# The tokens of expert slots: indirect scatters to DRAM and index loads replaced by fp32 products of two matrices (one block of gated cross-attention and an 8-expert layer, Trainium2)

## The chip, the cores and the metric

One core of one Trainium2 chip. The metric is device time in microseconds (us). The core's engines run their own queues and meet at semaphores: PE (TensorE), DVE (VectorE), ACT (ScalarE), POOL (GpSimd) and SP (SyncE, which here only issues DMAs).

## What is computed

```python
# x, ctx: (32, 64, 128); 16 heads of 8; 8 experts, 128 -> 512 -> 128; everything fp32
x = x + tanh(g_xattn) * cross_attention(layernorm(x), ctx, mask)
h = layernorm(x).reshape(-1, 128)              # 2048 tokens
gates = softmax(h @ w_red @ normalised(wg).T)  # 8 experts
e = argmax(gates)                              # one expert for each token
y = gelu(h @ w1[e] + b1[e]) @ w2[e] + b2[e]
x = x + tanh(g_ffn) * y * gates[e]
```

## The kernel before, in words

The 2048 tokens are 16 tiles of 128 rows (NT = 16). Two stages follow one another.

The attention stage runs 26 steps, `base` from -4 to 21; in a step every engine works on another tile (tile(k) is tile base + k). For the tile of the step TensorE makes the scores (L920, L931), VectorE their maxima and differences (`row_max` L733, `under_max` L739), ScalarE the exponentials; a step later TensorE transposes the probabilities (L940) and weighs the values (L976); VectorE divides (`recip` L686, `o_sb` L704) and adds the residue (L694). Two layer norms run in each step: statistics on VectorE, the root on GpSimd (L395, L399), the normalised rows on VectorE (`x2n` L790 for the second norm, `xn_sb` L796 for the first one of a coming tile). GpSimd also spreads the keys of the coming tile (`k_st` L408) and adds the attention's bias to x (L446). The order on each engine is that of the program text.

Routing belongs to the same steps, four to six of them behind a tile's scores. TensorE transposes x2n (L970) and makes the 8 logits (L996). VectorE finds the largest and writes `onehot` (L749 to L778). TensorE ranks the tile's tokens within their expert (L1032, L1033: `before_bf` counts earlier tokens of the tile, `seen` those of earlier tiles). Expert e owns the slots e * 2048 onwards; a token's slot is its expert's start plus its rank: `slot_prod`, L749, with the sum in `slot_f`, and `slot` by L784. GpSimd copies the tile's token numbers (L469) and scatters them with an indirect DMA into `token_of_slot` in DRAM (L473), which a DMA has filled with the number 2048 ("no token") in step 0 (L434, L435). `slot` and `token` have four buffers; a tile waits for the scatter of two tiles before (L467, L782), and the last two have buffers of their own.

Behind the last step TensorE counts each expert's tokens (L1049 to L1051), and VectorE writes the plan (L814 to L825): for each of the 23 expert tiles (NM) its expert and the slot at which its 128 slots begin. GpSimd clears the eight gather buffers `tok` meanwhile (L478). TensorE runs 66 products that nobody reads, to be warm (L877, `keep_warm`).

The expert stage has 23 tiles. SP waits for all scatters and for the stored rows, reads a tile's slot from the plan and loads its 128 token numbers (`idx`, L362, L363), eight buffers ahead. GpSimd gathers the tokens' rows (`tok`, L492) seven tiles ahead and scatters the finished rows (`res`) to the output (L485): per tile first the scatter of tile j, then the gather of tile j + 7. VectorE copies the expert's first weights (`w1_now`, L834, behind a register load of the expert's number), copies idx to `out_idx` (L839), and writes `res` (L848). TensorE transposes (L1075), multiplies by w1 (L1067) and w2 (L1086); ScalarE copies and applies gelu (L587, L595).

## Time and profile before

| | us |
|---|---|
| median of 3 runs | 229.27 (228.06 to 230.61) |
| the profiled execution | 228.89 |
| its span | 227.2 |
| busy in the span: PE, DVE, POOL, ACT | 175.7, 130.8, 125.3, 103.8 |

The span runs from the first to the last record of the profile; what lies around it is in the time but not in the profile. Times within the span are counted from its start. A record names the engine, the line of the kernel, and result <- operands; "xN" says how many instructions a row holds, and brackets give the idle time of the engine ahead of it with what ended it. Busy shares of a whole span mix both stages; what a change is worth is read from the stage that it touches.

### The profile page before, as it was taken

The numbers are of one execution on the slowest core, as the hardware profiler recorded it, in microseconds if no ns is written. First come the engines' busy times: TensorE is split into PE (matmuls) and PEld (weight loads), VectorE is DVE, ScalarE is ACT, GpSimd is POOL, SyncE is SP. The second block draws the span as 40 slices with busy tenths as digits, with TensorE's granted clock in tenths as the row PEclk, the third lists the DMA queues.
The fourth block names the chain that finished last, engine by engine and source line by source line (L and its number), as shares of the span: only waits on it lengthen the run. The fifth ranks groups of instructions, "written<-read, shape, count | busy, mean of one in ns | idle before, by whom it ended". The sixth has DMA issues, their size and how long they took to land.

```text
span 227.2 us, 5018 instructions
## 1 busy us (share of the span) xinstructions
PE 175.7 (77%) x1430; PEld 140.8 (62%) x1430; DVE 130.8 (58%) x541; ACT 103.8 (46%) x329; POOL 125.3 (55%) x214
## 2 busy tenths in 40 slices
PE   0886999999996999999988630260599999999760
PEld 0652567788764778767767420350499999878650
DVE  2526387888996999999888834700124343423210
ACT  2332356677663677666545213000155565554420
POOL 5537633555277455676643543601757777777760
PEclk9999999999999999999999855587589999999997
DMA  3161022222035333433327110000322221220000
GB/s 102 33 171 50 4 59 61 62 70 72 23 78 66 82 55 71 61 77 70 71 23 122 47 37 16 12 0 0 89 69 59 63 63 44 72 56 22 27 19 0
DMA packets 18771, 12.37 MB, mean 54 GB/s; under 512 B 7180, under 2 KB 15889, under 8 KB 18744
## 3 DMA queue, kind: packets, MB, share of 16 engines
q1 hardware_dynamic: 15928, 8.58, 17.9%
q0 software_dynamic: 2384, 3.27, 5.4%
q8 instruction: 12, 0.20, 0.5%
q14 instruction: 15, 0.12, 0.4%
q10 hardware_dynamic: 432, 0.20, 0.3%
HBM read 9.70 MB, written 3.72 MB: 59 GB/s over the span
## 4 chain that ended last, share of the span: by engine, by line
PE 41%; DVE 17%; issue 13%; DMA 12%; POOL 5%; another core or an unknown queue 1%; ACT 1%; POOLq 1%; SPq 0%; DVEq 0%
PE ps_O L976 9%; DMA token_of_slot<-token,slot 9%; PE ps_PT L1086 5%; PE ps_S L931 5%; PE ps_T L1067 4%; DVE under_max L739 4%; DVE row_max L733 4%; POOL out_dram L485 3%; PE ps_QKV L1067 3%; PE ps_PT L940 3%; DMA tok<-token_rows,idx 3%; DVE o_sb L704 2%; PE ps_M L992 2%; PE ps_T L996 2%; DVE recip L686 1%
## 5 line engine op out<-in xcount | busy, mean ns | idle before, releaser
L976 PE MATMUL ps_O<-v_st,probsT 128*128 128x108 f32 x256 | 37.1, 279 | 0.7 <-ACT probsT L517 0.7
L517 ACT COPY probsT<-ps_PT 128x512 f32<-128x512 f32 x32 | 18.6, 586 | 35.0 <-PE ps_PT L940 35.0
L976 PEld LDWEIGHTS ps_O<-v_st,probsT 128*128 128x128 f32 x256 | 32.6, 193 | 2.3 <-ACT probsT L517 1.7
L492 POOL DMA_INDIRECT tok<-token_rows,idx x23 | 23.7, 1031 | 18.5 <-DMA idx<-token_of_slot 12.4
L473 POOL DMA_INDIRECT token_of_slot<-token,slot x16 | 16.6, 1035 | 28.7 <-issue 24.8
L485 POOL DMA_INDIRECT out_dram<-res,out_idx x23 | 23.7, 1031 | 9.9 <-issue 6.1
L587 ACT COPY tokT<-ps_S 128x128 f32<-128x128 f32 x23 | 6.1, 265 | 44.6 <-PE ps_S L1075 44.6
L1086 PE MATMUL ps_PT<-w_sb,hidT 128*128 x184 | 25.1, 279 | 1.0 <-issue 0.8
L931 PE MATMUL ps_S<-k_st,qT 32*64 32x256 f32 x256 | 23.0, 432 | 3.1 <-remote 1.8
L733 DVE TENSOR_REDUCE row_max<-ps_S 128x8 f32<-128x512 f32 x32 | 20.6, 686 | 7.1 <-PE ps_S L931 6.7
L1086 PEld LDWEIGHTS ps_PT<-w_sb,hidT 128*128 128x128 f32 x184 | 22.4, 191 | 2.3 <-issue 2.0
L834 DVE COPY w_now<-w_sb 128x516 f32 x23 | 10.7, 465 | 18.0 <-issue 14.0
L940 PE MATMUL ps_PT<-ident,probs 128*128 128x128 f32 x128 | 20.6, 286 | 0.0
L848 DVE SCALAR_TENSOR_TENSOR res<-ps_PT,tok 128x128 f32<-128x128 f32 x23 | 8.1, 351 | 21.6 <-PE ps_PT L1088 20.8
L739 DVE TENSOR_TENSOR under_max<-ps_S,row_max 128x512 f32<-128x512 f32 x32 | 20.4, 679 | 0.0
L395 POOL TENSOR_SCALAR veps<-mv 128x1 f32<-128x1 f32 x32 | 6.1, 190 | 24.6 <-DVE mv L721 13.3
L399 POOL TENSOR_TENSOR rstd<-veps,minus_half 128x1 f32<-128x1 f32 x32 | 17.8, 557 | 2.7
L408 POOL TENSOR_TENSOR k_st<-kT,own_head 128x512 f32<-128x512 f32 x16 | 16.8, 1048 | 4.4 <-ACT qT L532 3.9
L940 PEld LDWEIGHTS ps_PT<-ident,probs 128*128 128x128 f32 x128 | 14.8, 147 | 6.1 <-issue 6.1
L550 ACT ACTIVATE probs<-under_max 128x1024 f32<-128x1024 f32 x16 | 16.9, 1059 | 1.8 <-DVE under_max L739 1.8
L931 PEld LDWEIGHTS ps_S<-k_st,qT 32*64 32x64 f32 x256 | 7.0, 138 | 15.2 <-PE ps_S L931 8.9
L1067 PE MATMUL ps_T<-tokT,w_now 128*128 128x128 f32 x96 | 14.8, 300 | 0.4 <-ACT tokT L587 0.4
(154 smaller groups left out, 368.8 us busy)
## 6 DMA issues: line engine op xcount, KB each, us to landing
w_sb<-in_w_b_dram SPq DMA_DIRECT2D x8, 258.0 KB, 3.0
w_sb<-in_w_dram SPq DMA_DIRECT2D x8, 256.0 KB, 3.4
token_rows<-x_all SPq DMA_DIRECT2D x16, 66.0 KB, 3.6
cT<-in_ctx_T_dram SPq DMA_DIRECT2D x16, 64.0 KB, 2.1
token_rows<-x2n SPq DMA_DIRECT2D x16, 64.0 KB, 4.7
x_all<-in_x_dram SPq DMA_DIRECT2D x1, 768.0 KB, 5.2
idx<-token_of_slot SPq DMA_DIRECT2D x23, 0.5 KB, 2.0
tok<-token_rows,idx POOLq DMA_INDIRECT x23, 2.9
```

The lines of the kernel that those rows point to most:

```text
L399: nc.gpsimd.tensor_tensor(rstd[:], veps[:], minus_half[:], ALU.pow).then_inc(rstd_done, 1)
L485: nc.gpsimd.indirect_dma_start(out_rows, bass.IndirectOffsetOnAxis(ap=out_idx[j.of(RING)][:, 0:1], axis=0), res[j.of(4)][:], None, bounds_ ...
L492: nc.gpsimd.indirect_dma_start(tok[j.of(RING)][:], None, rows_dram, bass.IndirectOffsetOnAxis(ap=idx[j.of(RING)][:, 0:1], axis=0), bounds_ ...
L517: nc.scalar.copy(probsT[:, cols], ps_PT[:, cols]).then_inc(PT_read, 1)
L550: nc.scalar.activation(probs[:], under_max[:], ACT.Exp).then_inc(probs_ready, 1)
L733: nc.vector.reduce_max(row_max[:, half * HP:half * HP + HP], ps_S[:, half * 512:half * 512 + 512].rearrange("p (h k) -> p h k", k=S), AX_X ...
L739: nc.vector.tensor_tensor(under_max[:, half * 512:half * 512 + 512].rearrange("p (h k) -> p h k", k=S), ps_S[:, half * 512:half * 512 + 51 ...
L931: ins = nc.tensor.matmul(ps_S[b * S:b * S + S, first:first + HG * S], qT[t.of(2)][rows, b * S:b * S + S], k_st[t.of(2)][rows, b * HG * S:( ...
L940: ins = nc.tensor.transpose(ps_PT[:, r * P:r * P + P], probs[:, r * P:r * P + P], ident[:])
L976: ins = nc.tensor.matmul(ps_O[:, r * VW:(r + REPEATS) * VW], probsT[:, r * P:r * P + P], v_st[:, tp.n, r * VW:r * VW + VW].unsqueeze(1).to ...
L1067: ins = nc.tensor.matmul(ps_H[j.of(2)][:, cols], w1_now[j.of(2)][:, cols], tokT[j.of(2)][:], start=True, stop=True)
L1086: nc.tensor.matmul(ps_Y[j.of(2)], hidT[j.of(2)][:, c * P:c * P + P], w2_sb[:, bass.ds(e, 1), c, :].rearrange("p o d -> p (o d)"), start=(c ...
```

## The change

The table in DRAM goes, with its clearing, the 16 scatters into it and the 23 loads from it. A slot number is now split in two: its chunk of 128 slots (128 chunks in all) and its place in the chunk. VectorE finds the chunk by rounding (`chunk_up`, `chunk_rows`); for this a third, one-row product takes 63.5 from each rank. GpSimd writes two 128 x 128 matrices for each tile: `place_hot`, 1 where a token's place is the column's, and `chunk_token`, the token's number less 2048 where its chunk is the column's. The product of the two, summed over the 16 tiles in one fp32 accumulator on TensorE (`list_tokens`), has at [place, chunk] the token of that slot less 2048. VectorE adds 2048 (`slot_token`) ahead of the plan, and takes a tile's indices as one column of it, with a register load of the chunk and a copy (`find_idx`): six ahead of the expert steps, the others in them. The products are issued in five of the last steps (`TABLE_TILES`). The memsets of `tok` move from behind the attention stage to step 0; `out_idx` goes, since all indices stay in `idx`.

```diff
+        CHUNKS = E * BIN // P
+        ROUND = 1.5 * (1 << 23)
...
+        TABLE_TILES = {NT + 1: range(0, 6), NT + 2: range(6, 12), NT + 3: range(12, 14), NT + 4: range(14, 15), NT + 5: range(15, NT)}
...
@@ SP, behind the attention steps
-            for p in range(2):
-                sp.wait_ge(scattered[p], NT // 2 * 16)
-                sp.wait_ge(x2n_stored[p], NT // 2 * 16)
-            sp.wait_ge(x2_stored, NT * 16)
-            sp.wait_ge(rows_planned, 1)
-
-            def token_numbers(step):
-                j = step.tile(0)
-                if j:
-                    if j.follows(RING):
-                        sp.wait_ge(idx_kept, j.n - RING + 1)
-                    row = sp.value_load(plan[0:1, 1, bass.ds(j.n, 1)], min_val=0, max_val=E * BIN + (NM - NT - 1) * P)
-                    sp.dma_start(idx[j.of(RING)][:], table_dram[bass.ds(row, P), :]).then_inc(idx_in[j.of(RING)], 16)
...
@@ GpSimd, setup_rest (step 0)
-                then(pool.memset(no_token[:], TOKENS))
-                pool.dma_start(table_dram.rearrange("(p c) o -> p (c o)", p=P), no_token[:]).then_inc(table_clear, 16)
+                nc.gpsimd.iota(chunk_int[:], pattern=[[1, CHUNKS]], base=int(ROUND), channel_multiplier=0).then_inc(iotas_ready, 1)
+                nc.gpsimd.iota(place_int[:], pattern=[[1, P]], base=0, channel_multiplier=0).then_inc(iotas_ready, 1)
+                pool.memset(slot_offset[:], -63.5).then_inc(slot_offset_ready, 1)
+                for i in range(RING):
+                    pool.memset(tok[i][:], 0.0).then_inc(tok_clear, 1)
@@ GpSimd, attention step, tile(-6)
-                    if 2 <= t.n < NT - 2:
-                        pool.wait_ge(scattered[t.of(2)], t.turn(2) * 16)
-                    nc.gpsimd.tensor_copy(token[own(t.n)][:], token_ids[:, bass.ds(t.n, 1)]).then_inc(token_ready, 1)
-                    pool.wait_ge(token_ready, t.n + 1)
-                    pool.wait_ge(slot_ready, t.n + 1)
-                    pool.wait_ge(table_clear, 16)
-                    nc.gpsimd.indirect_dma_start(table_dram, bass.IndirectOffsetOnAxis(ap=slot[own(t.n)][:, 0:1], axis=0),
-                                                 token[own(t.n)][:, 0:1], None).then_inc(scattered[t.of(2)], 16)
+                    pool.wait_ge(rows_found, t.n + 1)
+                    nc.gpsimd.tensor_scalar(place_hot[:, t.n, :], place_row[:], chunk_rows[:, 0:1], slot_f[:, 0:1],
+                                            ALU.add, ALU.is_equal).then_inc(place_ready, 1)
+                    nc.gpsimd.tensor_scalar(chunk_token[:, t.n, :], chunk_row[:], chunk_up[:, 0:1], token_under[:, t.n:t.n + 1],
+                                            ALU.is_equal, ALU.mult).then_inc(index_ready, 1)
...
@@ GpSimd, behind the attention steps: the memsets of tok go, the waits for stored rows come
-            for i in range(RING):
-                pool.memset(tok[i][:], 0.0).then_inc(tok_clear, 1)
             pool.wait_ge(tok_clear, RING)
+            for p in range(2):
+                pool.wait_ge(x2n_stored[p], NT // 2 * 16)
+            pool.wait_ge(x2_stored, NT * 16)
...
-                    pool.wait_ge(idx_in[j.of(RING)], (j.turn(RING) + 1) * 16)
+                    pool.wait_ge(idx_ready, j.n + 1)
...
@@ VectorE, setup_routing (step 1)
+                nc.vector.tensor_copy(chunk_row[:], chunk_int[:])
+                nc.vector.tensor_scalar(place_row[:], place_int[:], -63.5, None, ALU.add)
+                nc.vector.tensor_copy(token_under[:], token_ids[:])
+                nc.vector.memset(slot_token[:, CHUNKS:], TOKENS)
...
@@ VectorE, attention step: behind slot_prod, logits and seen; behind top; the slot's cast goes
+                if tr:
+                    dve.wait_ge(slot_summed, tr.n + 1)
+                    nc.vector.tensor_scalar(chunk_up[:], slot_f[:], 1.0 / P, ROUND, ALU.mult, ALU.add).then_inc(chunk_found, 1)
...
+                if tr:
+                    dve.wait_ge(chunk_found, tr.n + 1)
+                    nc.vector.tensor_scalar(chunk_rows[:], chunk_up[:], ROUND, float(P), ALU.subtract, ALU.mult).then_inc(rows_found, 1)
...
-                if tr:
-                    dve.wait_ge(slot_summed, tr.n + 1)
-                    if 2 <= tr.n < NT - 2:
-                        dve.wait_ge(scattered[tr.of(2)], tr.turn(2) * 16)
-                    nc.vector.tensor_copy(slot[own(tr.n)][:], slot_f[:]).then_inc(slot_ready, 1)
...
@@ VectorE, behind the attention steps and count_done
+            dve.wait_ge(table_done, NT)
+            nc.vector.tensor_scalar(slot_token[:, 0:CHUNKS], ps_S[:, 512:512 + CHUNKS], float(TOKENS), None, ALU.add).then_inc(table_read, 1)
...
+            def find_idx(j):
+                chunk = dve.value_load(plan[0:1, 1, j.n:j.n + 1], min_val=0, max_val=CHUNKS + NM - NT - 1)
+                nc.vector.tensor_copy(idx[:, j.n:j.n + 1], slot_token[:, bass.ds(chunk, 1)]).then_inc(idx_ready, 1)
...
@@ VectorE, expert step, in place of the copy to out_idx
+                if step.tile(GATHER_AHEAD):
+                    find_idx(step.tile(GATHER_AHEAD))
...
+            for n in range(GATHER_AHEAD - 1):
+                find_idx(Tile(n))
...
@@ TensorE
+            def list_tokens(tiles):
+
+                for n in tiles:
+                    pe.wait_ge(place_ready, n + 1)
+                    pe.wait_ge(index_ready, n + 1)
+                    if n == 0:
+                        pe.wait_ge(shifted, 2 * NT)
+                    nc.tensor.matmul(ps_S[:, 512:512 + CHUNKS], place_hot[:, n, :], chunk_token[:, n, :], start=n == 0, stop=n == NT - 1,
+                                     skip_group_check=True).then_inc(table_done, 1)
...
-                    nc.tensor.matmul(ps_T[:, RANK:RANK + E], ones_bf[:], seen[:], start=False, stop=True).then_inc(rank_done, 1)
+                    nc.tensor.matmul(ps_T[:, RANK:RANK + E], ones_bf[:], seen[:], start=False, stop=False)
+                    nc.tensor.matmul(ps_T[:, RANK:RANK + E], ones_bf[0:1, :], slot_offset[:], start=False, stop=True).then_inc(rank_done, 1)
+                if step.base in TABLE_TILES:
+                    list_tokens(TABLE_TILES[step.base])
```

## Rows read from the trace of the kernel before

**Rows 1.** The chain that ended last, in order of time: start, length, what.
```profile
14.11 0.43 PE ps_QKV L892 x2
...
130.00 8.87 DMA token_of_slot<-token,slot
...
142.78 10.91 DMA token_of_slot<-token,slot
...
154.78 1.99 DMA idx<-token_of_slot
```

**Rows 2.** Timeline from 129 to 152 us: start, length, engine, line, instruction.
```profile
129.35 0.17 PE L1032 MATMUL ps_T<-onehot,before_bf 128*128 128x8 bf16 x1
...
133.73 0.16 DVE L749 CUSTOM_DVE_ANT_0 slot_prod<-ps_T,onehot 128x8 f32<-128x8 f32 x1
...
133.96 0.45 PE L970 MATMUL ps_M<-ident,x2n 128*128 128x128 f32 x1 [2.32 <-DVE x2n L790]
...
134.60 0.23 DVE L778 TENSOR_SCALAR onehot<-iota_e,top_at 128x8 bf16<-128x8 f32 x1
...
135.21 0.17 PE L1032 MATMUL ps_T<-onehot,before_bf 128*128 128x8 bf16 x1
...
141.38 0.15 DVE L814 TENSOR_SCALAR tiles_up<-ps_O 1x8 f32<-1x8 f32 x1
...
143.66 2.24 DVE L825 TENSOR_SCALAR plan<-plan_e 1x23 int32<-1x23 f32 x1
...
145.96 5.25 PE L877 MATMUL ps_PT<-before_bf,ident_bf 128*128 128x128 bf16 x66 [4.61 <-DVE plan L825]
```

**Rows 3.** Windows: busy us (instructions) of PE, PEld, DVE, ACT, POOL, granted clock, DMA.
```profile
130.00:143.00 13.00, 2.62 (x16) 1.68 (x15) 6.12 (x51) 3.10 (x10) 5.72 (x11) 0.50 0.15 36
```

**Rows 4.** Timeline of the expert stage.
```profile
157.66 1.07 POOL L492 DMA_INDIRECT tok<-token_rows,idx  x1 [11.80 <-DMA idx<-token_of_slot]
...
161.59 2.05 PE L1067 MATMUL ps_T<-tokT,w_now 128*128 128x128 f32 x8 [0.45 <-ACT tokT L587]
...
165.56 1.00 POOL L492 DMA_INDIRECT tok<-token_rows,idx  x1 [0.30 <-issue]
...
167.32 1.16 PE L1067 MATMUL ps_T<-tokT,w_now 128*128 128x128 f32 x8
...
167.43 0.35 DVE L848 SCALAR_TENSOR_TENSOR res<-ps_PT,tok 128x128 f32<-128x128 f32 x1 [0.98 <-PE ps_PT L1088]
...
168.61 1.16 POOL L485 DMA_INDIRECT out_dram<-res,out_idx  x1 [2.05 <-DVE res L848]
...
220.73 0.98 POOL L485 DMA_INDIRECT out_dram<-res,out_idx  x1 [0.30 <-issue]
```

**Rows 5.** Timeline of one attention step with routing (step 11, and the start of 12).
```profile
95.81 0.35 DVE L790 TENSOR_SCALAR x2n<-x_all,mv,rstd 128x128 f32<-128x128 f32 x1
...
96.07 0.34 DVE L796 TENSOR_SCALAR xn_sb<-x_all,mv,rstd 128x128 f32<-128x128 f32 x1
...
96.71 0.54 DVE L686 RECIPROCAL recip<-ps_O 64x16 f32<-64x16 f32 x2 [0.29 <-PE ps_O L976]
...
97.74 1.05 POOL L408 TENSOR_TENSOR k_st<-kT,own_head 128x512 f32<-128x512 f32 x1
```

**Rows 6.** Timeline of an early attention step, before any routing.
```profile
35.44 1.04 POOL L408 TENSOR_TENSOR k_st<-kT,own_head 128x512 f32<-128x512 f32 x1 [1.08 <-ACT qT L532]
...
35.91 0.65 DVE L796 TENSOR_SCALAR xn_sb<-x_all,mv,rstd 128x128 f32<-128x128 f32 x1
```

**Rows 7.** Groups by line: count, busy us, mean ns, idle before with its causes.
```profile
L446 POOL TENSOR_TENSOR x_all<-x_all,attn_bias 128x128 f32<-128x128 f32 x16 | 7.4, 463 | 0.1
L478 POOL MEMSET tok<- 128x260 f32 x8 | 2.1, 328 | 0.0
L381 POOL TENSOR_SCALAR_AFFINE_SELECT ident<-ident 128x128 f32<-128x128 f32 x1 | 0.3, 288 | 0.2 <-POOL ident L380 0.2
L834 DVE COPY w_now<-w_sb 128x516 f32 x23 | 10.7, 465 | 18.0 <-issue 14.0 <-ACT hidT L595 4.0
```

More of the change, by code:

```diff
@@ L188, in flamingo_block @@
         slot_f = sb("slot_f", [P, 1])
-        slot = [sb(f"slot{i}", [P, 1], U32) for i in range(4)]
-        token = [sb(f"token{i}", [P, 1], U32) for i in range(4)]
+        chunk_up, chunk_rows = sb("chunk_up", [P, 1]), sb("chunk_rows", [P, 1])
+        place_hot = sb("place_hot", [P, NT, P])
+        chunk_token = sb("chunk_token", [P, NT, CHUNKS])
+        slot_token = sb("slot_token", [P, CHUNKS + NM - NT], U32)
         half_down = sb("half_down", [1, E])
@@ L204, in flamingo_block @@
         plan = sb("plan", [1, 2, NM], I32)
[L206 to L207 removed]
+        idx = sb("idx", [P, NM], U32)
         tok = [sb(f"tok{i}", [P, ROW]) for i in range(RING)]
@@ L276, in flamingo_block @@
         ps_Y = [ps_PT[:, 0:D], ps_PT[:, 512:512 + D]]
-        def own(n):
-            return n % 2 + (2 if n >= NT - 2 else 0)
         def v_tile(t):
```

45 lines of the change are left out of this document (20 added, 25 removed).

## The prediction, before the result was known

> **What bounds the kernel now.** I read the chain that ended last first, in order of time, because it shows which wait ends last in each stage; then the timeline of the stretch where the chain leaves the engines, then the groups by line for durations. In the chain [rows 1] the attention stage is a sequence of TensorE and VectorE work until 130 us. Then it rests on two scatters of token numbers into token_of_slot: 8.87 us from 130.00, which holds the slot write of the last-but-two tile (a buffer of four is reused), and 10.91 us from 142.78, after which SP reads the plan and loads a tile's indices from DRAM (1.99 us). Only then does GpSimd gather the first 128 rows, at 157.66 [rows 4]. In the same stretch TensorE has 2.62 us of work in 13 us, at a granted clock of 0.50, which is its lower level of 1.2 GHz [rows 3]. Behind 160 us the stage is paced by GpSimd: a gather and a scatter for each tile; six gathers start within 7.9 us (157.66 to 165.56), 1.32 each, so 2.63 us a tile. From the first scatter at 168.61 GpSimd runs without a real pause to its last one at 220.73, and 6.5 us follow; so the first scatter sets the end: 58.6 us lie from it to the end of the span, 227.2 us [rows 4].
>
> **The sum's base.** The profiled execution took 228.89 us: its span of 227.2 and 1.7 around it. The median of the runs is 229.27, 0.4 above it.
>
> **What goes.** On the path: both scatter waits, the load of indices, SP's wait for the plan. Off it: GpSimd's 16 casts and 16 indirect DMAs in the attention stage, the clearing DMA, the copy to out_idx (0.15 us a tile on VectorE).
>
> **What comes, from the drain on.** Times here are on the old axis, with the attention stage unchanged up to 129.5; what it gains or loses is added later. TensorE's new products (one for each tile, fp32, 128 x 128 x 128) are queued in order: six behind the rank of tile 12, six behind that of tile 13, two, one, one. Such a product takes 0.43 us at the low clock (L892 in [rows 1]) and about half at the high one. The rank of tile 12 runs at 129.35 [rows 2], the clock has by then fallen, so six take 2.6 us: 129.5 to 132.1. Tile 14's transposition waits behind them though its input is there. From such a transposition to the end of the rank behind it there are 1.42 us in [rows 2] (133.96 to 135.38), 1.45 with its hand-over: 133.55. Six more products: 136.15 (134.85 if the clock has come back by then; I take the low one, since TensorE pauses between the two lots). Another 1.45: rank of tile 14 at 137.6. VectorE from slot_prod to onehot takes 1.10 us (133.73 to 134.83 [rows 2]), 0.1 more with the two new small writes, and hand-overs and the last rank 0.35: 139.15. Without the twelve products in the queue this point would be at about 135, so they cost some 4 us here, and these are not hidden.
> Then slot_prod with its accumulator 0.3, chunk_up and chunk_rows 0.2 each: 139.85. GpSimd writes the two matrices. Nothing like it stands in the trace; the nearest rows are a 128x128 product of two tensors, 0.463 us, and a 128x128 select with a comparison, 0.288 us [rows 7]; the bounds are that 0.29 below and the 1.05 us of the 128x512 k_st [rows 5] above. With one tensor read and two operations I take 0.4 each: 140.75. The last product 0.1 + 0.45, the three small count products some 0.35: 141.65 for the point that stands at 141.38 in [rows 2]. So up to the plan nothing is lost, since the stall of 8.87 us pays for it all. The plan's chain from there to its last write is 2.28 us (141.38 to 143.66); that write took 2.24 us because GpSimd's eight memsets of tok ran beside it, and these now stand far ahead, so it takes 0.17: with the reading of the table and one more wait the plan is ready at 144.25.
> VectorE now makes the indices: a register load, 0.64 us by the idle time ahead of w_now (14.0 us over 22, [rows 7]), and a copy of 0.15, so 0.8 each; six of them come before the first w_now. First index 145.05. GpSimd started its gather 0.89 us after the index landed (156.77 to 157.66), so 145.95, which is **11.7 us earlier**. The next thing that could be late, the last store of token rows, is issued near 140 and lands about 4 us later: it is hidden, by 2 us.
>
> **The start of the experts.** GpSimd: seven gathers take 7.9 + 1.0 us (157.66 to 165.56 and its own length), so its first scatter can't come before 155.15. TensorE: the 66 warming products, 5.25 us from 144.3, end at 149.55; the gather lands at 148.85; w_now for tile 0 is behind six indices: 144.25 + 4.8 + 0.64 + 0.43 = 150.1. So the first expert product starts at 150.2 (161.59 now). From there to the first result's end there are 6.2 us now. TensorE's warming ended at 151.2 and its first expert product came at 161.59, and the first four products took 2.05 us against 1.16 later [rows 4]; it now goes on directly, at the high level, which gives back 0.89 us twice: 154.6. A scatter that waits for its result starts 0.83 later, so 155.4 instead of 168.61: **13.2 us earlier**. In the rest VectorE's own work in a step becomes 0.47 + 0.35 + 2 x 0.64 + 0.15 = 2.25 us, below GpSimd's 2.63, which hides it; uncovered, the added 0.64 would come on each tile.
>
> **The attention stage.** VectorE's queue sets the period; in a step it waits only 0.29 us for TensorE (recip at 96.71, [rows 5]). The added small writes take the place of the slot cast and cost about nothing. What matters is what GpSimd does beside them. Now it sits idle for the slot, issues its scatter, and starts k_st at 97.74, behind xn_sb. In the new order the matrices start as soon as chunk_rows is written, about 0.5 us ahead of x2n, 95.3; they end near 96.15, and k_st, whose inputs have long been there, follows at once until 97.2. VectorE's x2n (95.81) and xn_sb (96.07) then fall among these. The trace shows what that does: where k_st ran from 35.44 to 36.48, xn_sb of 35.91 took 0.65 us instead of 0.34 and ended 0.08 after k_st [rows 6]. So I let x2n pass between the matrices and k_st, and xn_sb end behind k_st, at 97.3: recip slips from 96.71 to 97.3, 0.6 us a step. This happens in the steps that have routing and a next normalisation, 7 of them: **+4.2 us**. Bounds: 0 if xn_sb gets in ahead of k_st, 1.05 a step (7.4) if x2n waits for k_st and xn_sb for the x2 sum of 0.46 behind it too. The eight memsets (2.1 us, [rows 7]) move to the start, where a normalisation can meet them as well: 0 to 2.1, I take 0.5, near the 0.31 of the row above. The third rank product is 8 columns wide; a rank product takes 0.17 us in the row and TensorE has 0.3 us of slack there: nothing.
> The Trainium skill ("SBUF — State Buffer", Who interferes with whom) says that a VectorE copy or scalar operation using both ports and a GpSimd instruction exclude each other for a whole instruction, and that the order of issue decides. The rows agree on the exclusion; by the order of issue alone xn_sb, which would start about when k_st does, could as well go first, which is the first rival below.
>
> **Sum.** 13.2 - 4.2 - 0.5 = 8.5 us: 228.89 - 8.5 = 220.4; I say 220.5.
>
> **Rivals.**
> 1. GpSimd never gets in VectorE's way: xn_sb goes ahead of k_st each time. For it speaks that x2n and xn_sb are queued back to back; against it the stretched row. 220.5 - 4.2 = 216.3.
> 2. Both normalisations lose: 7 x 1.05 in place of 4.2, 223.7. For it: GpSimd's k_st starts without a gap behind the matrices. Against it: in the stretched row only one instruction was waited for.
> 3. Slower. GpSimd's two comparing writes take as long as the 128x512 row, 1.05 us each. Then k_st ends near 98.5 in each step, recip slips by 1.9 us, 7 x 1.9 = 13.3; x2n of the three last steps loses 1.3 each, 4; the drain has 2 x 0.65 more on its path. With the 0.5 that is 19.1 against 13.2: about 235. It decides from about 0.75 us for each write. For it: two operations with a comparison against per-partition values stand nowhere in the trace; against it: the comparing 128x128 select of 0.288 us.
> 4. The change doesn't do what it says, something else holds the first gather: the warming products or the last stores. If the clock stays low, 66 products of 0.11 us end 2 us later: 222.5. This lies inside the range.
>
> **Chances.** The forecast 0.45, with its own range of 218 to 223.5; the first rival 0.25; the second (and the fourth) 0.17; the third 0.08; some lesser form of the third that ends within 1% 0.05. The range takes in the first two rivals, the clock's return in the second lot of products (-1.3) and the lower bound of GpSimd's writes, and leaves out the third: 215 to 227. Within 1% means 227.0 to 231.6, about what runs of this kernel can tell from no change (they spread from 228.06 to 230.61). Faster 0.86, within 1% 0.06, slower 0.08.
>
> **What would show it.** In the profile after: no DMA in the chain between the last rank and the first gather; the first gather some 11.7 us earlier less what attention loses; GpSimd's first scatter behind its seventh gather; the first expert products near 1.2 us for four; L877's products directly ahead of them. For attention: xn_sb at 0.6 to 1.2 us in the steps 6 to 12 and a period 0.6 us longer (rival 1: 0.34 and no change; rival 2: x2n stretched as well); GpSimd's matrices near 0.4 us (rival 3: 0.75 and more). The twelve products show in the drain as two lots of 2.6 us ahead of tile 14's and 15's transpositions; lots of 1.3 us would mean that the clock had returned. The forecast is wrong if the first gather starts less than 8 us earlier, or the step's period grows by more than 1 us.

## The result, and the profile after

| | before | after |
|---|---|---|
| median of 4 runs, us | 228.86 (228.06 to 230.61) | 214.10 (213.78 to 215.21) |
| profiled execution: time, span | 228.89, 227.2 | 215.21, 212.9 |

The ratio is 0.9346, with a 95% interval of 0.9288 to 0.9405: faster by 14.8 us. I had forecast 220.5, a gain of 8.4, and a range down to 215.0; the median lies 0.9 below it. The two spans, cut at the same events (the rank of tile 12, the first and the last scatter), are to be set against the terms of my sum:

| stretch | before | after | moved | forecast |
|---|---|---|---|---|
| start to rank of tile 12 | 129.35 | 128.55 | -0.8 | +4.7 |
| rank of tile 12 to first scatter | 39.26 | 28.89 | -10.4 | -13.2 |
| first to last scatter | 52.12 | 50.45 | -1.7 | 0 |
| last scatter to end of span | 6.47 | 5.01 | -1.5 | 0 |

Three of the four went better than forecast, the attention stage by 5.5 us, and one, the second stretch (the drain of the last tiles), worse, by 2.8. First the step of the attention stage that answers to [rows 5], in the timeline of the kernel after (start, length, engine, line, instruction):

```profile
94.58 0.86 POOL L455 TENSOR_SCALAR place_hot<-place_row,chunk_rows,slot_f 128x128 f32<-128x128 f32 x1 [1.40 <-DVE chunk_rows L754]
...
94.96 0.34 DVE L778 TENSOR_SCALAR x2n<-x_all,mv,rstd 128x128 f32<-128x128 f32 x1
95.21 0.33 DVE L784 TENSOR_SCALAR xn_sb<-x_all,mv,rstd 128x128 f32<-128x128 f32 x1
95.43 0.80 POOL L457 TENSOR_SCALAR chunk_token<-chunk_row,chunk_up,token_under 128x128 f32<-128x128 f32 x1
95.89 0.54 DVE L673 RECIPROCAL recip<-ps_O 64x16 f32<-64x16 f32 x2 [0.34 <-PE ps_O L982]
96.20 1.03 POOL L393 TENSOR_TENSOR k_st<-kT,own_head 128x512 f32<-128x512 f32 x1
```

GpSimd's matrices take 0.80 to 0.86 us, twice the 0.4 that I took. And yet x2n and xn_sb keep their 0.34 and 0.33 although place_hot runs beside both; k_st starts 0.66 after xn_sb has ended. recip still waits 0.34 for TensorE, which has no pause in this step and sets its period, 6.53 us as before. The drain, in the chain of waits (start, length, what):

```profile
128.55 0.18 PE ps_T L1040
...
128.86 1.98 PE ps_S L909 x12
...
132.17 2.86 PE ps_S L909 x12
...
137.07 0.80 POOL place_hot L455
137.87 0.79 POOL chunk_token L457
...
138.79 0.17 DVE slot_prod L736
...
139.45 0.80 POOL place_hot L455
140.25 0.79 POOL chunk_token L457
...
141.18 0.77 PE ps_S L909 x2
...
144.98 6.36 PE ps_PT L873 x66
```

No DMA stands in the chain any more where [rows 1] have 8.87 and 10.91 us. The two lots of six products are there, 1.98 and 2.86 (a row counts two records for each product). But GpSimd's matrices stand in the chain twice: those of tile 14 as well, because slot_prod of tile 15 waits until they have read slot_f. The granted clock of the window that [rows 3] show, with the columns as there:

```profile
130.00:143.00 13.00, 8.88 (x43) 7.03 (x42) 5.26 (x50) 2.99 (x10) 7.13 (x10) 0.50 0.09 27
```

Again 0.50, the 1.2 GHz level, now with 8.88 us of TensorE's work instead of 2.62. Last, the timeline of the expert stage, against [rows 4]:

```profile
145.96 0.15 DVE L819 COPY idx<-slot_token 128x1 uint32 x1 [1.04 <-issue]
...
147.11 1.28 POOL L476 DMA_INDIRECT tok<-token_rows,idx  x1 [6.08 <-DVE idx L819]
...
151.91 1.13 PE L1078 MATMUL ps_T<-tokT,w_now 128*128 128x128 f32 x8 [0.45 <-ACT tokT L571]
...
157.44 1.02 POOL L469 DMA_INDIRECT out_dram<-res,idx  x1 [1.22 <-DVE res L841]
...
207.89 0.98 POOL L469 DMA_INDIRECT out_dram<-res,idx  x1 [0.30 <-issue]
```

The first gather starts 10.55 us earlier, the first four products take 1.13 us instead of 2.05, and the first scatter comes 11.17 earlier.

### The profile page after: what moved, and what is told of

Its sections match the earlier page's. It is cut to its first block, busy times and chain, and to the rows that moved or that the text cites. A ratio compares the mean times of both kernels' runs of the same rounds, so it can differ in the third digit from the quotient of the medians.

```text
span 212.9 us, 5059 instructions
## 1 busy us (share of the span) xinstructions
PE 183.9 (86%) x1478; PEld 148.3 (70%) x1478; DVE 131.2 (62%) x561; ACT 103.6 (49%) x329; POOL 130.9 (61%) x215
## 4 chain that ended last, share of the span: by engine, by line
PE 66%; DVE 10%; issue 9%; POOL 6%; POOLq 1%; ACT 1%; DVEq 0%
PE ps_O L982 13%; PE ps_S L937 9%; PE ps_PT L946 6%; PE ps_PT L1097 6%; PE ps_T L1078 4%; POOL out_dram L469 4%; PE ps_QKV L1078 4%; PE ps_PT L873 3%; PE ps_S L909 3%; PE ps_T L1002 2%; PE ps_S L926 2%; PE ps_M L998 2%; PE ps_QKV L887 2%; DVE row_max L720 2%; PE ps_QKV L890 2%
## 5 line engine op out<-in xcount | busy, mean ns | idle before, releaser
L469 POOL DMA_INDIRECT out_dram<-res,idx x23 | 23.4, 1018 | 7.9 <-issue 5.2
L455 POOL TENSOR_SCALAR place_hot<-place_row,chunk_rows,slot_f 128x128 f32<-128x128 f32 x16 | 13.5, 842 | 20.3 <-DVE chunk_rows L754 20.3
L579 ACT ACTIVATE hidT<-ps_T,w_now 128x128 f32<-128x128 f32 x48 | 13.7, 376 | 1.2 <-PE ps_T L1078 1.2
```

The costliest lines, as they stand in the source:

```text
L469: nc.gpsimd.indirect_dma_start(out_rows, bass.IndirectOffsetOnAxis(ap=idx[:, j.n:j.n + 1], axis=0), res[j.of(4)][:], None, bounds_check=TO ...
```

## The experiments

All are edits of the kernel after, except the fourth, which edits the kernel before, and after_again, which is the kernel after unedited. The kernel before was run beside each: it came out at 229.4 us in the first batch (experiments 1, 2, 4, 5), 233.7 in the second (7), 232.2 in the third (6, counts_first, early_plan) and 233.5 in the fourth (3, two_buffers, early_plan_66). The table gives what the runs are read by: medians, and in the profiled executions the time from the rank of tile 12 (TensorE) to the rank of tile 15, the first gather and the first scatter, with the two lots of products directly behind the ranks of tiles 12 and 13 (their lengths in the timeline, 0.07 more than the pieces in the chain above).

| kernel | median us (range) | rank 12 at | to rank 15 | to gather | to scatter | lots |
|---|---|---|---|---|---|---|
| after | 214.10 (213.8 to 215.2) | 128.55 | 9.08 | 18.56 | 28.89 | 2.05, 2.93 |
| after_again | 214.55 (213.4 to 215.4) | 128.71 | 8.17 | 17.65 | 27.07 | 1.60, 1.60 |
| extra_tensor | 217.18 (216.9 to 217.3) | 128.19 | 10.35 | 21.49 | 31.34 | 2.93, 1.60 |
| extra_scalar | 219.11 (218.9 to 219.4) | 128.99 | 11.81 | 23.44 | 33.22 | 1.60, 2.15 |
| table_late | 213.89 (213.6 to 216.2) | 128.84 | 8.20 | 17.48 | 27.06 | none |
| last_on_vector | 212.29 (211.8 to 213.4) | 128.58 | 9.14 | 17.15 | 26.71 | 2.13, 2.93 |
| warm_44 | 214.81 (213.2 to 215.1) | 128.73 | 9.14 | 18.62 | 28.10 | 2.12, 2.93 |
| combined | 213.90 (212.6 to 215.8) | 129.10 | 8.16 | 17.35 | 26.77 | none |
| counts_first | 211.58 (211.0 to 211.9) | 128.94 | 8.17 | 15.21 | 24.75 | 1.60, 1.60 |
| two_buffers | 213.74 (211.8 to 215.7) | 128.61 | 6.67 | 15.33 | 25.50 | 1.60, 1.60 |
| early_plan | 209.51 (208.6 to 211.2) | 128.13 | 6.14 | 12.41 | 23.00 | none |
| early_plan_66 | 208.11 (207.7 to 208.8) | 128.99 | 6.14 | 12.40 | 21.89 | none |

**1. probe: what GpSimd's forms cost, and whom they stop.**

```diff
+            for i, t in enumerate(tests):
+                pool.wait_ge(probe_d, i)
+                pool.memset(token_under[:, 0:1], 0.0).then_inc(probe_p, 1)
+                t(0).then_inc(probe_q, 1)
...
+            for i in range(7):
+                dve.wait_ge(probe_p, i + 1)
+                for k in range(2):
+                    nc.vector.tensor_scalar(k_st[0][:, k * P:k * P + P], x_all[:, k, :], veps1[:, 0:1], rstd1[:, 0:1], ALU.subtract, ALU.mult).then_inc(probe_e, 1)
```

> The kernel after with seven GpSimd instructions put behind all its own work, each started together with a pair of VectorE 128x128 tensor_scalar (the form of xn_sb), and one more such VectorE instruction alone behind each. The time is longer by the added work and says nothing; the durations are what is wanted. Theory T (a GpSimd instruction that reads one tensor and two per-partition values does not shut VectorE's two-port instructions out for its length; one that reads two tensors does): the VectorE pair beside the two-pointer 128x128 and 128x512 takes within 0.1 us of the pair alone (about 0.34 each), and beside the 128x512 tensor_tensor one of the pair is stretched to 0.8 us or more. Rival R (every GpSimd instruction shuts it out for its length, and in the attention stage the order of issue alone spared xn_sb): one of the pair is stretched beside all of the long ones, so beside the two-pointer 128x512 to at least 0.8 us. For the price of the matrices: if the 0.80 us of a 128x128 matrix is mostly a fixed cost of the two per-partition values, the 128x16 form takes 0.5 us or more and the immediate form of 128x128 0.4 or less; if it goes by column, 128x16 takes about 0.2 and 128x512 about 2.5 to 3.

The timeline behind the last scatter (L486, L488 and L491 with two pointers, L487 with constants, L490 with two tensors; L871 is VectorE's pair):

```profile
210.37 0.82 POOL L486 TENSOR_SCALAR probsT<-probs,chunk_rows,slot_f 128x128 f32<-128x128 f32 x1
210.44 0.83 DVE L871 TENSOR_SCALAR k_st<-x_all,veps,rstd 128x128 f32<-128x128 f32 x2 [1.95 <-POOL token_under L496]
...
211.96 0.64 POOL L487 TENSOR_SCALAR probsT<-probs 128x128 f32<-128x128 f32 x1
...
213.27 2.07 POOL L488 TENSOR_SCALAR probsT<-probs,chunk_rows,slot_f 128x512 f32<-128x512 f32 x1
213.32 1.05 DVE L871 TENSOR_SCALAR k_st<-x_all,veps,rstd 128x128 f32<-128x128 f32 x2 [0.26 <-POOL token_under L496]
...
218.66 1.26 POOL L490 TENSOR_TENSOR probsT<-probs 128x512 f32<-128x512 f32 x1
218.73 1.52 DVE L871 TENSOR_SCALAR k_st<-x_all,veps,rstd 128x128 f32<-128x128 f32 x2 [0.26 <-POOL token_under L496]
...
220.85 0.48 POOL L491 TENSOR_SCALAR probsT<-probs,chunk_rows,slot_f 128x16 f32<-128x16 f32 x1
```

Such a pair takes 0.60 where GpSimd does nothing beside it (95.81 to 96.41 in [rows 5]). Beside the two-tensor form it takes 1.52: the first write 1.27, ending 0.08 behind GpSimd, and the second 0.33. One of the two stood until GpSimd was through. Beside the tensor_scalar of 2.07 us it takes 1.05: the first write 0.79, and the second 0.33, done a microsecond before GpSimd (214.37 against 215.34). So the first was held for a part of GpSimd's instruction, not for its length. T's difference between the forms is there, though its "within 0.1 us" missed (0.23 and 0.45 more for the pair). R's 0.8 us was all but reached by the 0.79, but not for R's reason, which would have this write end with GpSimd at 215.34; it ended at 214.11. What held it for 0.45 us is open. The Trainium skill ("SBUF — State Buffer", Who interferes with whom) says that the other engine "fully blocks (not throttle)". The two-tensor row agrees with it; the two writes that were over a microsecond before the 2.07 us had passed do not, and there the measurement decides. The price: (2.07 - 0.82) over 384 columns is 3.3 ns a column, which leaves 0.40 fixed with two pointers, 0.21 with constants. The 0.46 of [rows 7], from which I had taken 0.4, is of another form: two tensors cost less here than one tensor and two per-partition values (0.82).

**2. kst_first: put the collision where the prediction had it.**

```diff
+                if step.tile(2):
+                    spread_keys(step.tile(2))
                 if t:
...
```

> GpSimd spreads the keys of the coming tile ahead of the two matrices instead of behind them, so k_st falls where the prediction had put it, upon x2n and xn_sb; all else as in the kernel after. Theory T (the 0.6 us a step that I predicted did not come only because the matrices take 0.8 each and push k_st behind xn_sb): x2n or xn_sb of the steps with routing is stretched to 0.6 us or more, recip slips by 0.3 to 0.7 a step in seven steps, and the time grows by 2 to 4 us on 214.1. Rival R (k_st beside the normalisations costs nothing on the path): within 0.7 us of 214.1, and x2n and xn_sb keep 0.33 to 0.41.

The timeline of one step:

```profile
95.13 1.04 POOL L393 TENSOR_TENSOR k_st<-kT,own_head 128x512 f32<-128x512 f32 x1 [1.42 <-DVE chunk_rows L754]
...
95.37 0.83 DVE L771 TENSOR_SCALAR onehot<-iota_e,top_at 128x8 bf16<-128x8 f32 x1
...
96.11 0.33 DVE L778 TENSOR_SCALAR x2n<-x_all,mv,rstd 128x128 f32<-128x128 f32 x1
```

k_st now starts earlier still and shuts out onehot (0.83 instead of 0.26 us), not the normalisations that T named. The period of such a step grows from 6.53 to 6.78: of the 0.57 lost, recip's wait for TensorE (0.34) takes up more than half. The median is 215.15 (214.65 to 215.91), 1.05 above the kernel after, between T's 2 to 4 and R's 0.7. So the exclusion that I predicted is real for the form of k_st, and even with it a collision in each step is worth 0.25 us.

**3. extra_tensor and extra_scalar: the same queue, with and without a second tensor.**

```diff
+                    for k in range(2):
+                        nc.gpsimd.tensor_tensor(extra_out[:, k, :], place_row[:], chunk_row[:], ALU.add).then_inc(extra_done, 1)
...
+                        nc.gpsimd.tensor_scalar(extra_out[:, k, 0:72], place_row[:, 0:72], 3.0, 5.0, ALU.add, ALU.is_equal).then_inc(extra_done, 1)
```

> The kernel after with two more GpSimd instructions for each tile, ahead of its two matrices: 128x128 tensor_tensor sums of place_row and chunk_row into a scratch tile that nobody reads (0.46 us each in the kernel before, the form of L446), so that what my prediction had supposed of the matrices themselves (0.4 each, shutting VectorE's x2n out for their length, and k_st pushed later) is there. Theory T: a GpSimd instruction that reads two tensors shuts the two-port writes of VectorE out for its length, so x2n or the write before it is stretched to 0.6 us or more, xn_sb and recip slip, and the rank of tile 12 comes 1.5 to 4 us later than the 128.6 of the kernel after. In the drain slot_prod waits for GpSimd 0.9 a tile longer in three or four tiles, 2.5 to 3.5 more. Rival R (the order of issue spares VectorE, whatever GpSimd's form): x2n at 0.33 to 0.41, rank of tile 12 within 0.5 us of 128.6; the drain's 2.5 to 3.5 alone are paid.

> The same as extra_tensor with another form: two 128x72 tensor_scalar with constants into the scratch tile (by the fixed 0.21 us and 3.33 ns a column of the probe's two rows with constants, 0.45 each). So GpSimd's queue is as long as in extra_tensor, and only the second tensor is missing. Theory T: x2n and xn_sb keep 0.33 to 0.5, the rank of tile 12 comes within 0.8 us of 128.6, and the time differs from extra_tensor's by what that loses in the attention stage, 1.5 to 4 us. Rival R: no difference between the two. A third possibility, that GpSimd's longer queue alone moves k_st into the scores' way, shows in both alike: scores that wait for k_st, rank of tile 12 later in both.

Timeline of extra_tensor:

```profile
93.93 0.87 POOL L460 TENSOR_TENSOR extra_out<-place_row,chunk_row 128x128 f32<-128x128 f32 x2 [0.75 <-DVE chunk_rows L761]
...
94.33 0.55 DVE L785 TENSOR_SCALAR x2n<-x_all,mv,rstd 128x128 f32<-128x128 f32 x1
94.80 0.34 DVE L791 TENSOR_SCALAR xn_sb<-x_all,mv,rstd 128x128 f32<-128x128 f32 x1
```

x2n is held until the second sum ends (94.80), 0.55 instead of 0.34; in extra_scalar it keeps 0.34. That is T's mechanism. But its price failed: recip's slack takes up 0.2 us, the period stays 6.53, and the rank of tile 12 comes at 128.19 and 128.99, not 1.5 to 4 us late. What both pay, they pay in the drain, by GpSimd's length alone: 0.87 us a tile more makes the first gather 3.8 later than in after_again, 1.16 a tile (1.06 and a gap of 0.10) 5.8 later. That is 4.4 and 5.0 times the length added; slot_prod waits for chunk_token in each of the last four tiles (0.90 to 2.33 us), which hides the unlike lots. A microsecond of GpSimd for each tile costs four and more in the drain and none in the attention stage.

**4. before_16: what the wait for a buffer was worth.** An edit of the kernel before: sixteen buffers for slot and token, no wait for an earlier scatter.

```diff
-        slot = [sb(f"slot{i}", [P, 1], U32) for i in range(4)]
+        slot = [sb(f"slot{i}", [P, 1], U32) for i in range(16)]
...
-                    if 2 <= t.n < NT - 2:
-                        pool.wait_ge(scattered[t.of(2)], t.turn(2) * 16)
```

> The kernel before with sixteen buffers each for slot and token instead of four, and none of the waits for a scatter two tiles back; the table in DRAM, its scatters and loads stay. Theory T (of the 10.4 us that the change gained in the drain, the 8.87 us of the second-last-but-one scatter's landing were a wait for a buffer, which could have gone without the change): last scatter some 6 us earlier, time 222 to 224 against 228.9. Rival R (the scatters of the drain land one behind another whatever the buffers, so that the stall only moves to the last landing): 227.5 to 229, with the last landing still 10 us or more behind its issue.

The chain of waits, against [rows 1]:

```profile
137.31 14.18 DMA token_of_slot<-token,slot
152.57 2.00 DMA idx<-token_of_slot
```

The last scatter is issued 5.5 us earlier and lands 2.2 earlier. Time 226.93 beside 229.38, ratio 0.989 (0.9838 to 0.9943). Its runs spread from 224.8 to 230.6, six of the ten below 227, so the time lies between T and R; the trace is R's, with the last landing 14.18 us behind its issue. Some 2.5 to 3 us could be had by buffers alone, but most of the 8.87 us was not a wait for a buffer: the landing moved to the last scatter. Among these runs it goes only where the table goes.

**5. memset_back: the memsets of tok back behind the attention stage.**

```diff
             attention_steps.run(attention)
+            for i in range(RING):
+                pool.memset(tok[i][:], 0.0).then_inc(tok_clear, 1)
```

> The eight memsets of tok go back behind the attention stage, as they stood in the kernel before; all else as in the kernel after. Theory T (moving them paid in the drain what a slow write of the plan cost there, about 2 us, and cost about 0.3 at the start): the time grows by 0 to 2 us, with GpSimd's memsets now at about 141 us, well ahead of the plan, since GpSimd's last matrix ends there and nothing but the memsets follows; then some VectorE writes between 141 and 143.3 are stretched and the first index comes 0 to 2 us later. Rival R (the memsets are hidden in either place): within 0.5 us of 214.1, x2n and xn_sb of the first tile at 0.34, and the first score 0.3 us earlier.

213.85 (213.47 to 215.44): R. The memsets run from 140.00 to 142.10 there, the plan's last write comes at 144.11 and takes 0.17. The 2 us which I credited to their move came from GpSimd having nothing else left to do.

**6. after_again and idle_loads: what differs between executions, and what the loads of indices cost.**

```diff
+            for j in range(NM):
+                sp.wait_ge(idx_ready, j + 1)
+                sp.dma_start(idle_in[:, j:j + 1], x.rearrange("b s (d o) -> (b s d) o", o=1)[j * P:j * P + P, :]).then_inc(idle_done, 16)
```

> The kernel after, unedited, so that the edits that run beside it have it on the same chip: the kernel before came out at 228.9 on one chip and 233.7 on another, while its variants with the tokens on the chip stayed between 212 and 215 on both. If the change also takes away what differs between chips (the landing of the small DMAs), this lies at 213.5 to 214.8 whatever the kernel before is on this chip; if not, it is 0.935 of the kernel before.

> The kernel after with 23 loads that nobody reads on SP's queue: 128 numbers of 4 bytes each into 128 partitions, one behind each index that VectorE makes, as the kernel before loaded its indices. Theory T (the 1.7 us that the change gained between the first and the last scatter, and the 1.5 us behind the last, went with those loads, which shared the DMA queues with the gathers and scatters): first to last scatter back from 50.4 to 52 or so, the tail from 5.0 to 6 or more, time 1.5 to 3 us above the kernel after on this chip. Rival R (they come from elsewhere): within 0.5 us of it, first to last scatter at 50.4 to 51.

after_again is at 214.55 where the kernel before is at 232.17, as its expectation had it: the gain is 14.8 us in the first comparison and 17.6 in this one. Its profiled execution has the same instructions with another clock. The window of 128 to 142 us, first in the kernel after:

```profile
128.00:142.00 14.00, 10.54 (x57) 8.68 (x57) 6.08 (x56) 3.39 (x12) 9.05 (x13) 0.56 0.12 36
```

and in after_again, with its lots in the timeline:

```profile
128.00:142.00 14.00, 8.34 (x58) 6.53 (x58) 6.83 (x60) 3.49 (x12) 9.20 (x13) 0.83 0.12 36
```
```profile
128.95 1.60 PE L909 MATMUL ps_S<-chunk_token,place_hot 128*128 128x128 f32 x12
...
131.74 1.60 PE L909 MATMUL ps_S<-chunk_token,place_hot 128*128 128x128 f32 x12
```

At a granted clock of 0.83 the first scatter follows the rank of tile 12 by 27.07 us, at 0.56 by 28.89. So 1.8 us of the drain change with the execution: 0.9 lie ahead of the first gather, and behind it the warming products took 6.36 and 5.34 us. The edits have to be read against the row with like lots. idle_loads is at 214.13, first to last scatter 50.68 (after_again 50.40), the tail 5.01. As R had it, the loads are not where the last 3 us come from.

**7. table_late, last_on_vector, warm_44 and combined: one suspect of the drain each.**

```diff
-        TABLE_TILES = {NT + 1: range(0, 6), NT + 2: range(6, 12), NT + 3: range(12, 14), NT + 4: range(14, 15), NT + 5: range(15, NT)}
+        TABLE_TILES = {NT: range(0, 5), NT + 3: range(5, 8), NT + 4: range(8, 15), NT + 5: range(15, NT)}
...
+                if tr and tr.n >= NT - 2:
+                    dve.wait_ge(rows_found, tr.n + 1)
+                    nc.vector.tensor_scalar(place_hot[:, tr.n, :], place_row[:], chunk_rows[:, 0:1], slot_f[:, 0:1],
+                                            ALU.add, ALU.is_equal).then_inc(last_place, 1)
...
-        WARM_AT_END, WARM_BEHIND_SCORES, WARM_FOR_PROJECTIONS, WARM_BEFORE_EXPERTS = {-2: 4, -1: 4, 0: 4}, 4, 4, 66
+        WARM_AT_END, WARM_BEHIND_SCORES, WARM_FOR_PROJECTIONS, WARM_BEFORE_EXPERTS = {-2: 4, -1: 4, 0: 4}, 4, 4, 44
```

> The kernel after with the sixteen products of list_tokens issued in other steps: five a step earlier, none behind the ranks of tiles 12 and 13, ten behind that of tile 15's predecessor and later, one last. Theory T (the two lots of 1.98 and 2.86 us in the chain at the low clock hold up the transpositions of tiles 14 and 15): the rank of tile 14 starts 3 us earlier or more against the rank of tile 12, the first gather 3 to 4 us earlier, the time 210 to 211.5. Rival R (behind them the GpSimd matrices of tiles 14 and 15, 1.66 us each, come last anyway, and the products are then in the way of the counts): first gather less than 1 us earlier, 213 to 214.5.

> The kernel after with the two matrices of tiles 14 and 15 written by VectorE instead of GpSimd. Theory T (in the drain the 0.80 us of each GpSimd matrix stands on the path: the two of tile 15, and the 1.26 us for which slot_prod of tile 15 waits for tile 14's): VectorE's writes take about 0.35 each as xn_sb does, so the first gather comes 1.4 to 2.2 us earlier and the time is 212 to 212.8. Rival R (the warming products that follow the plan and the row of gathers take up what the plan gains): within 0.5 us of 214.1.

> The kernel after with 44 instead of 66 warming products ahead of the experts. Theory T (the warming products end at 151.34, about 1.2 us behind the landing of the first gather, and so hold the first expert product): first expert product 0.9 to 1.2 us earlier, at the same length of 1.1 to 1.2 us for four, and 213.0 to 213.4. Rival R1 (GpSimd's seventh gather ends at 156.6 and sets the first scatter): the gain is capped at 0.8 us. Rival R2 (the shorter warming leaves the clock at 0.5 longer): the first expert products take 2 us and the time grows by 0.5 to 1.5.

> The three edits of table_late, last_on_vector and warm_44 in one kernel. If their gains add as theory T has them (3.5, 1.4 and 0.9): about 208.5, with the first gather near 141. If one engine then sets the end whatever comes ahead of it (GpSimd's row of gathers and scatters, 50.4 us from the first scatter to the last), the gain still adds, since all of it lies ahead of the first gather; if the edits take away the same wait, 210.5 or more.

table_late goes against T: the rank of tile 15 and the first gather come as in after_again. Without the lots slot_prod waits for GpSimd in each tile (0.48, 1.08, 1.27, 1.27 us), and the last eight products take 3.87 us at the low level behind the last rank. last_on_vector did what T said: VectorE writes a matrix in 0.34 us, and against the kernel after, with like lots, the gather comes 1.4 earlier. warm_44 gains 0.8 us at the first scatter (R1's cap) and nothing that its runs can show. combined comes to 213.9 and not to 208.5: table_late's last eight products, 3.78 us there, stand behind VectorE's faster matrices.

**8. two_buffers and counts_first: the two orders that hold the drain.**

```diff
-        slot_f = sb("slot_f", [P, 1])
+        slot_f = sb("slot_f", [P, 2])
...
-                    if tr.follows(1):
-                        dve.wait_ge(index_ready, tr.n)
+                    if tr.follows(2):
+                        dve.wait_ge(index_ready, tr.n - 1)
```

> The kernel after with two buffers each for slot_f, chunk_up and chunk_rows and nothing else. Theory T (GpSimd's 1.66 us a tile, twice what I took, stands on the path of the drain not only behind the last rank but in each tile, since slot_prod waits for the matrices of the tile before): those waits (0.48, 1.07 and 1.26 us of VectorE) go, the rank of tile 15 comes 1 to 2 us earlier against that of tile 12, and the time is 1 to 2.5 us below the kernel after. Rival R (TensorE's lots of products hold the same tiles as long): rank of tile 15 within 0.5 us, time within 0.7.

```diff
             nc.tensor.matmul(ps_O[0:1, 0:E], ones_row[:, 0:1], half_down[:], start=False, stop=True).then_inc(count_done, 1)
+            list_tokens(range(14, NT))
...
-            dve.wait_ge(table_done, NT)
-            nc.vector.tensor_scalar(slot_token[:, 0:CHUNKS], ps_S[:, 512:512 + CHUNKS], float(TOKENS), None, ALU.add).then_inc(table_read, 1)
...
             nc.vector.tensor_scalar(plan[:, 0], plan_e[:], float(E - 1), None, ALU.min).then_inc(plan_ready, 1)
+            dve.wait_ge(table_done, NT)
+            nc.vector.tensor_scalar(slot_token[:, 0:CHUNKS], ps_S[:, 512:512 + CHUNKS], float(TOKENS), None, ALU.add).then_inc(table_read, 1)
```

> The kernel after with the last two products of list_tokens (tiles 14 and 15) behind the products that count the tokens, and slot_token behind the plan. Theory T (my prediction had put the plan behind the last matrices, where it need not stand: its 2.3 us lie on the path only by the order of the queues): the plan is ready at about 141 instead of 144.8, the last product still at 141.2 to 142, the first index at 143 to 143.5, so the first gather 2.5 to 3 us earlier and 211 to 212. Rival R (the warming products or the register load with its 1.04 us ahead of the first index take it back): gather less than 1 us earlier, 213 to 214.

With two buffers the rank of tile 15 comes 1.5 us earlier than in after_again, at the same lots, and the first gather 2.3: T in the trace. Its runs spread over 3.9 us, so the median (213.74) settles nothing. counts_first is as T had it, in the trace and in the time: the plan is ready before the last product's result is read (timeline).

```profile
140.79 0.77 PE L908 MATMUL ps_S<-chunk_token,place_hot 128*128 128x128 f32 x2 [1.25 <-POOL chunk_token L457]
141.53 0.17 DVE L812 TENSOR_SCALAR plan<-plan_e 1x23 int32<-1x23 f32 x1
...
142.99 0.16 DVE L818 COPY idx<-slot_token 128x1 uint32 x1 [1.11 <-issue]
```

The gather is 2.4 us earlier than in after_again, just short of T's 2.5, and the time 211.58 against 214.55.

**9. early_plan and early_plan_66: a version that beats both.** The edits of 8, with the products of tiles 0 to 3 a step earlier, those of tiles 4 to 11 behind the transposition of x2n, and 44 or 66 warming products.

```diff
+        MIDDLE_TILES = {NT + 1: range(4, 6), NT + 2: range(6, 9), NT + 3: range(9, 12)}
...
                     ins.then_inc(oxT_done, 1)
+                if step.base in MIDDLE_TILES:
+                    list_tokens(MIDDLE_TILES[step.base])
```

> The edit of counts_first with three more: slot_f, chunk_up and chunk_rows in two buffers, so that slot_prod need not wait for the matrices of the tile before; the products of tiles 4 to 11 behind the transposition of x2n, where TensorE waits for VectorE, instead of behind the ranks; 44 warming products. If the waits of the drain add as I read them (slot_prod 2.8 us for the matrices in three tiles, of which half is hidden behind TensorE's lots; the lots themselves 2 to 3 us): rank of tile 15 at 135 instead of 137.6, first gather 141 to 142, time 207.5 to 210. If the drain then hangs on GpSimd's matrices, 1.6 us for each of the last four tiles: first gather 143 to 144, time 209.5 to 211.

> early_plan with 66 warming products again instead of 44. In early_plan they ended 1.2 us ahead of the first gathered rows, and the second lot of expert products then took 2.05 us against 1.16 later (clock at its lower level), with the first scatter at 151.13 waiting 1.5 us for its result. Theory T (the pause behind the shorter warming let the clock fall): with 66 they end at about 143.5, the second lot takes 1.1 to 1.2, the first scatter comes 1 to 1.2 us earlier, 208 to 209. Rival R (the clock in this stretch differs between executions whatever the kernel, as it did in the drain of two executions of the kernel after): no difference beyond 0.5 us from 209.5.

209.51 and 208.11. The second lot of expert products in early_plan (timeline):

```profile
146.49 2.05 PE L1084 MATMUL ps_QKV<-tokT,w_now 128*128 128x128 f32 x8 [0.45 <-ACT tokT L575]
...
151.13 1.06 POOL L473 DMA_INDIRECT out_dram<-res,idx  x1 [1.50 <-DVE res L844]
```

and in early_plan_66:

```profile
147.06 1.13 PE L1084 MATMUL ps_QKV<-tokT,w_now 128*128 128x128 f32 x8 [0.45 <-ACT tokT L575]
...
150.88 1.02 POOL L473 DMA_INDIRECT out_dram<-res,idx  x1 [0.31 <-issue]
```

TensorE had waited 1.2 us for the gathered rows ahead of the first lot in early_plan, 0.7 in the other; the second lot then ran at the low level in the one and at the high one in the other. The medians differ by 1.4 us, as T had it. But combined, with 44 warming products, paused about as long (1.16 us) and had its second lot at the high level:

```profile
149.73 0.30 PE L1100 MATMUL ps_S<-ident,tok 128*128 128x128 f32 x1 [1.16 <-DMA tok<-token_rows,idx]
...
152.17 1.13 PE L1092 MATMUL ps_QKV<-tokT,w_now 128*128 128x128 f32 x8 [0.45 <-ACT tokT L573]
```

So T's cause, the pause, is not shown; R's, a clock that differs between executions, is not ruled out for the traces. early_plan_66 against the kernel before has a ratio of 0.8918 (0.8877 to 0.8959).

## Why the prediction was wrong, point by point

- **What bounds the kernel, and that it goes**: right. No DMA is left in the chain between the ranks and the first gather, and the waits for scatters and for the load of indices are gone.
- **The attention stage, +4.2: the step that failed**, with its sign. I had x2n held until both matrices end, and so xn_sb still to come when k_st starts. GpSimd's form with per-partition values does not shut VectorE out for its length (probe; x2n and xn_sb at 0.34 and 0.33 beside place_hot), so both are over before k_st. The order of issue, which I had weighed, did not decide it: place_hot had begun 0.38 us ahead of x2n, which ran all the same. And where a two-tensor form does hold a VectorE write, a step costs nothing (extra_tensor) or 0.25 us (kst_first). I had counted 0.6: xn_sb held for 0.9, less the 0.29 that recip waits for TensorE anyway. The hold was 0.21 and 0.57 there, so less or nothing is left of it.
- **GpSimd's matrices, 0.4 each**: mis-sized, 0.80 to 0.84, inside the bounds, for I took the nearest row in size and not in form. By rival 3 that alone should have made the kernel slower, "from about 0.75 us for each write". It did not, as the whole price in the attention stage hung on the exclusion: with 1.16 us a tile more, extra_scalar still has the rank of tile 12 at 128.99.
- **The drain, -13.2**: -10.4 in this execution, -12.2 in after_again. On the path I counted the matrices of the last tile alone, at half their length; slot_prod waits for those of the tile before in three of the last four tiles (0.48, 1.07 and 1.26 us), in after_again in all four; without that wait the gather comes 2.3 us earlier (two_buffers). Of the others, the first index comes 1.19 us behind the plan where I had 0.8, and the warming products took 6.36 where I had 5.25. The lots, 2.6 each in the sum, took 1.98 and 2.86, or 1.60 at the clock of after_again.
- **The memsets, +0.5, and the plan's write, -2**: the plan's last write fell from 2.24 to 0.18 us, but not through the move; with the memsets in either place no difference could be measured (memset_back).
- **The rest, 58.6 us from the first scatter on**: 55.5. I had fixed it. The tail behind the last scatter is 6.4 to 6.5 us in both kernels with the table and 5.0 to 5.1 in all without it; it is not the loads (idle_loads). What ends there is open. The 1.7 us between the scatters are open too: before_16, with all its loads, takes 50.85, and memset_back, without them, 51.19, so much of it may belong to the one execution of before. That this gain of 3.2 and the drain's shortfall of 2.8 nearly cancel is luck.
- **The attention stage's own gain, 0.8**, was not foreseen. In the kernel before one step takes 7.94 us instead of 6.53, where TensorE stops among the scores:

```profile
72.00 0.66 PE L931 MATMUL ps_S<-k_st,qT 32*64 32x256 f32 x8 [1.76 <-remote]
```

before_16 has such a gap in the same step (1.33); in the sixteen profiles without the table the scores of that step run through, 1.41 us for both halves. So the gap goes with the table; why, stays open. Of its 1.4 us only 0.8 arrive at the rank of tile 12, since the kernel after came to this step 0.8 later (70.37 against 69.58); kernels without the table came to it between 69.75 and 70.91, so the 0.8 is no firm number.

Rival 1 (216.3) had the attention stage's cost right, nothing, and lies 2.2 us above the result. Its reason, that GpSimd never gets in VectorE's way, holds for the matrices and not for k_st (kst_first).

Neither sign by which the forecast was to be known as wrong came: the first gather is 10.55 us earlier, the period unchanged. Both signs looked only to the slow side. The first also did not fit my own sum, by which the gather would come 11.7 - 4.7 = 7.0 earlier, less than the 8 of the sign.

## What to carry to other kernels

Take an unseen instruction's price from a row of the same form (how many tensors, which scalars), not of the same size; and before charging a collision to each step, ask whether this form holds the other engine at all, and how much of the hold the next instruction would have waited anyway. A chain of short steps on several engines pays a longer instruction once per tile wherever a single buffer makes the next tile wait for it: look for such buffers first. When a long wait is removed, ask again what order the queues behind it need: here the plan could move ahead of the last product, for 3 us.

## What the hardware showed that I had not expected

- GpSimd's 128x512 sum of two tensors took 1.26 us, its 128x512 tensor_scalar of one tensor 1.92 with constants and 2.07 with two pointers.
- A VectorE write of 128x128 took 0.34 us alone, 1.27 beside that sum, ending with it, and 0.79 beside the tensor_scalar of 2.07, ending 1.2 us ahead of it; the write behind it took 0.33 both times.
- The granted clock of the same stretch of the same kernel was 0.56 in one execution and 0.83 in another, worth 1.8 us.
- Scatters of 128 numbers of 4 bytes landed up to 14.18 us after their issue; issued closer together, they landed little earlier. The medians of the kernel with them lay between 228.9 and 233.7 us, the two of the kernel without at 214.1 and 214.6.
